# A recommendation tower's setup on one core: U, picks and V's first term in a new order, and a dense split in two parts

## What was changed

The vector engine makes nine one-hots before the first transposes, then all the others without first term matmuls between the picks; the sum of w1's rows comes ahead of the tables' split, and the small weights' sums come behind V. The tensor engine does U, then the five picks in a run, then V's nine first-term steps. The ring has nine one-hots instead of seven, and the temporary buffers share one tensor. The dense split is in two parts, the first (top1d and 128 of 1024 columns) behind V, the second behind the second tile's products. Of U's transfers of each stage, the scalar engine issues the first two and SyncE the others. Each table is loaded in two transfers (112 and 13 partitions), the small inputs in two pieces, of which the first comes before the tables. Fourteen matmuls on zeros run on TensorE before U.

```diff
-RING = 7
+TABLE_PARTS = ((0, 112), (112, PICK_ROWS))
+RING = 9
 BEFORE_V = 3
-V_AFTER = ((0, 1), (2, 3), (4, 5), (6, 7), (8,))
+ACT_PARTS = 2
+FIRST_DENSE = P
+WARM = 14
...
+FIRST = [("w1a", 2 * P), ("w1b", 2 * P), ("mult", VN), ("minus", 4), ("numbers", SLICES)]
+SMALL = [("zmult", 2), ("z1a", 2 * H), ("z1b", 2 * H), ("xa", 2 * H), ("xb", 2 * H), ("cin_b", 2)]
...
-        pick_bank = [([z_bank, m_bank] + near)[i % 4] for i in range(n_pick)]
+        pick_bank = [(z_bank, m_bank, near[1])[i % 3] for i in range(n_pick)]
...  sync
+            sp.dma_start(first_all[:], io["first"]).then_inc(first_loaded, 16)
             for i in range(n_pick):
-                sp.dma_start(table[:, i * SLICES:(i + 1) * SLICES, :],
-                             tables[PICK0 + i].rearrange("(p s) k -> p s k", s=SLICES)).then_inc(table_loaded, 16)
+                for p0, p1 in TABLE_PARTS:
+                    sp.dma_start(table[p0:p1, i * SLICES:(i + 1) * SLICES, :],
+                                 tables[PICK0 + i].rearrange("(p s) k -> p s k", s=SLICES)[p0:p1]
+                                 ).then_inc(table_loaded, 16)
...
                 sp.wait_ge(pre_free, len(UQ) * (s + 1))
-                for p, a, b in UPARTS[s]:
...
-                    sp.dma_start(dst, src).then_inc(u_written[s % 4], 16)
+                for n in range(ACT_PARTS, len(UPARTS[s])):
+                    sp.dma_start(*u_part(s, n)).then_inc(u_written[s % 4], 16)
...  vector
+            dve.wait_ge(first_loaded, 16)
+            nc.vector.tensor_tensor(small["w1a"], small["w1a"], small["w1b"], ALU.add).then_inc(w1r_ready, 1)
+
-            dve.wait_ge(table_loaded, 16 * n_pick)
+            dve.wait_ge(table_loaded, 16 * n_pick * len(TABLE_PARTS))
...
-                if n == 0:
-                    dve.wait_ge(pick_ready, n_pick if s else 3)
+                if s and n == 0:
+                    dve.wait_ge(pick_ready, n_pick)
...
-            for i in range(n_pick):
-                make_hot(i)
+            make_hots(0, RING)
             turn(0, 0)
             bring_near(0, 0)
+            make_hots(RING, n_pick * SLICES)
             turn(0, 1)
             turn(0, 2)
+            products(0, 0, 0)
             bring_near(0, 1)
-            for h in range(2):
-                for g in range(4):
-                    products(0, g, h)
-
-            split_dense()
+            for g in range(1, 4):
+                products(0, g, 0)
+            for g in range(4):
+                products(0, g, 1)
...  (V's sums and products stand here, as before)
+            dve.wait_ge(small_loaded, 16)
+            nc.vector.tensor_tensor(small["z1a"], small["z1a"], small["z1b"], ALU.add).then_inc(zw_ready, 1)
...
+            dve.wait_ge(dense_loaded, 32)
+            split(0, dense[1], high[1], part[1][:], 1)
+            split_batch(1, 0, FIRST_DENSE)
...
+                if n == 1:
+                    split_batch(2, FIRST_DENSE, B)
...  scalar
+                act.wait_ge(pre_free, n)
+                for part in range(ACT_PARTS):
+                    act.dma_start(*u_part(s, part)).then_inc(u_written[s % 4], 16)
+
+            take_pick(0)
+            act.wait_ge(preset, 1)
+            fill_mov(0, 0, True)
+            take_pick(1)
+            fill_mov(0, 1, True)
+            for i in range(2, n_pick):
                 take_pick(i)
-                for v in V_AFTER[i]:
-                    take_v(v)
+            take_v(0)
+            act.wait_ge(pick_ready, n_pick)
+            fill_mov(0, 0, False)
+            for v in range(1, len(VSTEPS)):
+                take_v(v)
             for bk in range(4):
                 act.sem_inc(tps_free[bk], 1)
-            act.wait_ge(preset, 1)
-            act.wait_ge(zw_ready, 3)
-            act.wait_ge(pick_ready, n_pick)
-            for h in range(2):
-                fill_mov(0, h, True)
-                fill_mov(0, h, False)
+            fill_mov(0, 1, False)
...  tensor
+            pe.wait_ge(zeroed, 1)
+            for _ in range(WARM):
+                nc.tensor.matmul(m_bank[:, 0:H], zero[:], zero[:], start=True, stop=True)
             pe.wait_ge(w1f_ready, 1)
...
             for i in range(n_pick):
                 pick(i)
-                if i == 0:
-                    pe.wait_ge(w1r_ready, 1)
-                for v in V_AFTER[i]:
-                    first_v(v)
+            pe.wait_ge(w1r_ready, 1)
+            for v in range(len(VSTEPS)):
+                first_v(v)
...  (mlp)
-                if n == 0:
-                    pe.wait_ge(dense_ready, 1)
+                if n < 2:
+                    pe.wait_ge(dense_ready, 2 + n)
```

More of the change, by code:

```diff
@@ L176, in build @@
         prod = [sb(f"prod{n}", [P, U_HALF, len(ROWS)]) for n in range(2)]
-        tmem = [sb(f"T{n}", [P, TPAIR * P]) for n in range(2)]
-        T = [m[:].rearrange("r (c b) -> r c b", b=P) for m in tmem]
+        tmem = sb("T", [P, 2 * TPAIR * P])
+        T = [tmem[:, n * TPAIR * P:(n + 1) * TPAIR * P].rearrange("r (c b) -> r c b", b=P) for n in range(2)]
         TP = [sb(f"TP{n}", [P, len(PAIRED), P]) for n in range(2)]
-        hot = tmem[0][:, 0:RING * B // 2].bitcast(BF16).rearrange("p (s b) -> p s b", b=B)
-        table = tmem[1][0:PICK_ROWS, 0:n_pick * SLICES * K].rearrange("p (s k) -> p s k", k=K)
-        parts = tmem[1][0:PICK_ROWS, n_pick * SLICES * K:n_pick * SLICES * K * 5 // 2].bitcast(BF16).rearrange(
+        hot = tmem[:, 0:RING * B // 2].bitcast(BF16).rearrange("p (s b) -> p s b", b=B)
+        spread = tmem[0:PICK_ROWS, RING * B // 2:]
+        table = spread[:, 0:n_pick * SLICES * K].rearrange("p (s k) -> p s k", k=K)
+        parts = spread[:, n_pick * SLICES * K:n_pick * SLICES * K * 5 // 2].bitcast(BF16).rearrange(
             "p (s t k) -> p s t k", t=3, k=K)
@@ L202, in build @@
         part = [sb("dense_part", [P, B], BF16), sb("top1d_part", [P, N1], BF16)]
-        zero = sb("zero", [F, H])
+        zero = sb("zero", [P, H])
+        first_all = sb("first", [P, sum(w for _, w in FIRST)])
         small_all = sb("small", [P, sum(w for _, w in SMALL)])
@@ L209, in build @@
         small = {}
-        for whole, names in ((small_all, SMALL), (top_all, TOP)):
+        for whole, names in ((first_all, FIRST), (small_all, SMALL), (top_all, TOP)):
             at = 0
@@ L253, in build @@
         w2_loaded = [sem(f"w2_loaded{n}") for n in range(2)]
+        first_loaded = sem("first_loaded")
         small_loaded = sem("small_loaded")
@@ L297, in build, with u_part @@
         WRITES = [sum(len(UPARTS[s]) for s in range(b, len(USTAGES), 4)) for b in range(4)]
+        def u_part(s, n):
+            g, r0, _ = USTAGES[s]
+            p, a, b = UPARTS[s][n]
+            row, j = (g * HALF + p) * HALF, a - p * F
+            dst = udram[row:row + HALF, j * H:(j + b - a) * H].rearrange("q (j h) -> j q h", h=H)
+            return dst, stage[s % 4][a - r0:b - r0, :].rearrange("j (q h) -> j q h", h=H)
         @block.sync
@@ L305, in _ @@
                 sp.dma_start(w2[:, cols], io["w2"][:, cols]).then_inc(w2_loaded[g], 16)
+            sp.dma_start(first_all[:], io["first"]).then_inc(first_loaded, 16)
             for i in range(n_pick):
-                sp.dma_start(table[:, i * SLICES:(i + 1) * SLICES, :],
-                             tables[PICK0 + i].rearrange("(p s) k -> p s k", s=SLICES)).then_inc(table_loaded, 16)
+                for p0, p1 in TABLE_PARTS:
+                    sp.dma_start(table[p0:p1, i * SLICES:(i + 1) * SLICES, :],
+                                 tables[PICK0 + i].rearrange("(p s) k -> p s k", s=SLICES)[p0:p1]
+                                 ).then_inc(table_loaded, 16)
             sp.dma_start(idx1[:], io["idx1"]).then_inc(idx_loaded[1], 16)
-            sp.dma_start(small_all[:], io["small"]).then_inc(small_loaded, 16)
             sp.dma_start(vidx[:], io["vidx"]).then_inc(vidx_loaded, 16)
             sp.wait_ge(zeroed, 1)
-            sp.dma_start(udram[UROWS:UROWS + 1, :].rearrange("o (j h) -> (o j) h", h=H), zero[:]
+            sp.dma_start(udram[UROWS:UROWS + 1, :].rearrange("o (j h) -> (o j) h", h=H), zero[0:F, :]
                          ).then_inc(uzero_written, 16)
-            for s, (g, r0, _) in enumerate(USTAGES):
+            sp.dma_start(small_all[:], io["small"]).then_inc(small_loaded, 16)
+            for s in range(len(USTAGES)):
                 sp.wait_ge(pre_free, len(UQ) * (s + 1))
-                for p, a, b in UPARTS[s]:
-                    row, j = (g * HALF + p) * HALF, a - p * F
-                    dst = udram[row:row + HALF, j * H:(j + b - a) * H].rearrange("q (j h) -> j q h", h=H)
-                    src = stage[s % 4][a - r0:b - r0, :].rearrange("j (q h) -> j q h", h=H)
-                    sp.dma_start(dst, src).then_inc(u_written[s % 4], 16)
+                for n in range(ACT_PARTS, len(UPARTS[s])):
+                    sp.dma_start(*u_part(s, n)).then_inc(u_written[s % 4], 16)
             sp.wait_ge(hot_ready, n_pick * SLICES)
```

(81 more changed lines are left out.)

## The program it belongs to

```python
def _cin_layer(x_prev, x0, W, b):
    return jnp.einsum('bik,bjk,hij->bhk', x_prev, x0, W) + b[None, :, None]
...
e = jnp.stack([tbl_0[ids[:, 0]], tbl_1[ids[:, 1]], ..., tbl_25[ids[:, 25]]], axis=1)   # 1024 x 26 x 32
x1 = _cin_layer(e, e, W1, b1)           # 128 x 26 x 26 weights
x2 = _cin_layer(x1, e, W2, b2)          # 128 x 128 x 26 weights
z = jnp.sum(jnp.concatenate([x1, x2], axis=1), axis=-1)                                # 1024 x 256
h = jnp.concatenate([z, dense_ctx], axis=1)                                            # 1024 x 272
h = jnp.maximum(h @ W_top1 + b_top1, 0.0)
h = jnp.maximum(h @ W_top2 + b_top2, 0.0)
y = h @ W_top3                          # 1024 x 1
```

## Where the time went without the edit

| | us |
|---|---|
| median of 3 runs (294.46 to 297.07) | 294.52 |
| profiled execution | 294.55 |
| its span | 292.7 |
| TensorE (PE) busy | 264.5 (90%) |
| VectorE (DVE) busy | 157.9 (54%) |
| ScalarE (ACT) busy | 159.9 (55%) |
| GpSimd (POOL) busy | 178.3 (61%) |

### One profiled run, no edit

The page is one execution under the profiler, slowest core; times in us unless marked ns, Lnnn a source line. Parts: engine busy times, 40 slices in busy tenths (PEclk is TensorE's granted clock), DMA queues, the critical chain, the costliest instruction groups (busy, mean ns, idle before and its releaser), DMA issues.

```text
span 292.7 us, 6400 instructions
## 1 busy us (share of the span) xinstructions
PE 264.5 (90%) x2450; PEld 240.1 (82%) x2450; DVE 157.9 (54%) x611; ACT 159.9 (55%) x496; POOL 178.3 (61%) x176
## 2 busy tenths in 40 slices
PE   0999999299259999999999999999999999999996
PEld 0444766299259999999999999999999999999995
DVE  7039967949999958326902962294249307800000
ACT  3263443856104857286657647673857276656603
POOL 4778716778897777777777777777777760000000
PEclk9999999779887999999999999999999999999999
DMA  7997765980100001100200020011001100100010
GB/s 234 259 290 205 203 164 190 388 333 9 29 6 17 13 14 24 29 15 16 37 16 12 15 37 17 15 20 33 15 12 29 25 17 0 27 0 2 0 26 1
DMA packets 20425, 20.45 MB, mean 70 GB/s; under 512 B 3889, under 2 KB 18848, under 8 KB 19627
## 3 DMA queue, kind: packets, MB, share of 16 engines
q1 hardware_dynamic: 14277, 11.35, 14.1%
q0 software_dynamic: 5952, 7.35, 9.3%
q10 hardware_dynamic: 166, 1.35, 1.4%
HBM read 14.81 MB, written 5.22 MB: 68 GB/s over the span
## 4 chain that ended last, share of the span: by engine, by line
PE 72%; DMA 9%; ACT 8%; DVE 6%; SPq 2%; issue 2%; DVEq 0%; ACTq 0%
PE tps L783 35%; PE z_bank L802 19%; DMA w<-in_top1d 5%; PE tps L832 4%; DVE V L552 3%; ACT mov L601 3%; PE tps L755 3%; PE tps L731 3%; ACT late L645 3%; DMA w<-in_w 2%; DMA udram<-scratch 2%; PE near L745 2%; PE z_bank L745 2%; SPq L324 2%; PE m_bank L850 1%
## 5 line engine op out<-in xcount | busy, mean ns | idle before, releaser
L355 POOL DMA_INDIRECT rows<-in_tbl,idx x168 | 174.0, 1036 | 53.5 <-issue 50.9
L783 PE MATMUL tps<-mov,prod 128*127 128x112 f32 (+1 forms) x1024 | 119.1, 278 | 6.7 <-DVE prod L482 6.0
L783 PEld LDWEIGHTS tps<-mov,prod 128*127 128x127 f32 (+1 forms) x1024 | 116.4, 194 | 10.2 <-issue 8.1
L621 ACT COPY T<-tps 127x272 f32<-127x272 f32 (+1 forms) x128 | 46.1, 365 | 39.6 <-PE tps L783 33.9
L802 PE MATMUL z_bank<-T,V 127*128 127x128 f32 (+1 forms) x464 | 56.7, 285 | 8.9 <-DVE V L554 5.6
L802 PEld LDWEIGHTS z_bank<-T,V 127*128 127x128 f32 (+1 forms) x464 | 55.4, 200 | 9.2 <-issue 9.2
L601 ACT COPY mov<-emb 32x208 f32<-32x208 f32 x128 | 47.6, 372 | 15.7 <-DVE emb L449 14.3
L490 DVE TENSOR_TENSOR prod<-near,emb 128x32 f32<-128x32 f32 (+4 forms) x320 | 39.8, 194 | 0.0
L482 DVE TENSOR_TENSOR prod<-near,emb 128x640 f32<-128x640 f32 (+4 forms) x80 | 38.3, 516 | 0.0
L497 DVE TENSOR_TENSOR prod<-near,emb 128x208 f32<-128x208 f32 (+1 forms) x64 | 16.8, 263 | 37.5 <-PE tps L783 37.1
L449 DVE STREAM_TRANSPOSE emb<-rows 128x448 f32<-128x448 f32 (+2 forms) x24 | 13.5, 603 | 36.0 <-DMA rows<-in_tbl,idx 36.0
(11 more groups left out here) (59 smaller groups left out, 171.9 us busy)
## 6 DMA issues: line engine op xcount, KB each, us to landing
udram<-scratch SPq DMA_DIRECT2D x22, 169.0 KB
rows<-in_tbl,idx POOLq DMA_INDIRECT x168, 2.3
w<-in_w SPq DMA_DIRECT2D x2, 832.0 KB, 6.8
late<-pids_dram ACTq DMA_DIRECT2D x1, 1280.0 KB, 10.5
late<-in_top SPq DMA_DIRECT2D x1, 1028.0 KB, 11.6
small<-in_small SPq DMA_DIRECT2D x1, 793.5 KB, 12.8
cross<-T SPq DMA_DIRECT2D x8, 84.5 KB
T<-in_tbl SPq DMA_DIRECT2D x5, 125.0 KB
```

The source lines that it names most:

```text
L355: nc.gpsimd.indirect_dma_start(out=rows[par][:, f * K:(f + 1) * K], out_offset=None, in_=tables[f], in_offset=bass.IndirectOffsetOnAxis(ap ...
L621: last = nc.scalar.copy(dst[:, :, :, u0:u0 + EVAC], src)
L783: last = nc.tensor.matmul(tps[bk][0:RN[c], v * w:(v + 1) * w], prod[h][:, u, R0[c]:R0[c] + RN[c]], mov[h][:, u, :, :], start=True, stop=True)
```

## Forecast, written ahead of the run

The matrix engine bounds everything after 105 us, so only setup and the first batch tile can give time; the second tile starts about 14 us earlier, 294.5 - 14 = 280.5 us, range 276 to 287.

## Measured

Run time went down by 4.4%.

The changed kernel takes 282.13 us (median of 4 runs, 281.33 to 282.65) against 294.49 us: the ratio is 0.9561, with a 95% interval of 0.951 to 0.9612. The profiled execution took 282.65 us, its span is 280.8 us.

The account below looks back on a forecast made before the run.

Parts of the forecast that it names:

- products would start near 44 us and V's sums between 54 and 57: VectorE, first tile: products start near 44 us instead of 51.35, so V's 15.5 us start near 54 to 57.
- V would be ready near 71, and the first tile's matmuls run from 52.5 to 68: V ready near 71 us instead of 87.4; on TensorE, 16.6 us of first-tile matmuls start near 52.5, end near 68.
- The sum: Whole kernel: second tile and everything behind it shift by about 14 us, so 294.5 - 14 = 280.5 us.
- U's transfers, issued by two engines, would let V's gathers go at some 41 us: V's gathers, issued from 44.9 us on when U's last transfer lands, would be issued at some 41 us.
- 5.5 us of VectorE's work behind V would be all that is taken back, and the second tile start near 84: Small weights' sums (2 us) and first split part (about 3.5) precede second tile's products; it starts near 84, not 98.2.
- ScalarE might block on its transfer issues, the way to 299 us: Twelve issues of up to 3.2 us put U's end and picks some 18 us later; slower by over 1%: 0.03.

## Looking back

### Why the prediction was right, and where its terms were off

**The main cause: V no longer waits for the dense load and its split, and this together with the earlier picks makes V ready 18.0 us sooner.** V's end went from 87.44 to 69.42 us. VectorE used to end the first tile's products near 61.5 us, stand 3.9 us for the dense inputs and split them until 72.0; V's sums now follow the products at once, which is 10.5 us. The products start 8.3 us earlier (43.07 instead of 51.35) and take 0.8 us longer. 10.5 + 8.3 - 0.8 = 18.0. With the whole split put back ahead of V, and all else changed, the kernel took 292.11 us against 293.91 before, so 1.8 us were left; with the split moved alone it took 287.95, a gain of 6.0. The whole change gained 12.4 us. The sum of the two is 7.8, because sooner products are worth little while V waits for a load that is not issued until 51.4 us: with the split put back VectorE stood 8.2 us for it.

**That products would start near 44 us and V's sums between 54 and 57: right, by two errors that cancel.** Measured 43.07 and 53.98. The forecast had the one-hots start 2 us earlier and run with hardly a stop. They started 7.9 us earlier (19.20 instead of 27.11), since the tables' split on VectorE could begin at 13.68 instead of 19.60 and the small weights' sums no longer stood before them; but after nine of them VectorE stood 5.94 us for the gathered rows of the first transposes. The place on the time axis was right with some luck. The picks in a run matter for it: with V's first-term matmuls back between them V's sums began at 57.7 us and the time was 284.23 us. What the order of the loads, the larger ring and the matmuls on zeros give was not tried by itself.

**That V would be ready near 71, and the first tile's matmuls run from 52.5 to 68: right, a little cautious.** Measured 69.4, and 51.5 to 65.9. The sum took 16.6 us for these matmuls from the trace before; they took 14.4, since the idle 6 us ahead of them, which had left them a granted clock of 0.50 between 56 and 60 us, were gone.

**That U's transfers, issued by two engines, would let V's gathers go at some 41 us: right in one trace, hidden in the other.** They went at 40.88 us in a repeat of the changed kernel, when U's last transfer landed, against 44.86 before; in the first trace a gather held up on GpSimd kept them until 45.6. Neither bound V: its sums followed the products without a wait in both. That two issuing engines are the reason was not tried by itself, as U's matmuls also began earlier.

**That 5.5 us of VectorE's work behind V would be all that is taken back, and the second tile start near 84: the step that was mis-sized.** The second tile started at 86.30 us, 84.70 in the repeat. The forecast's own positions, V ready near 71 and the second tile near 84, leave 13 us between the two, 2.2 more than the 10.8 before; with the whole 5.5 us taken back the gain would have been 16.4 - 5.5 = 10.9 us and not 14. Measured were 16.9 us behind V's end (15.0 in the repeat), so 6.1 were taken back.

The top layers started 9.7 us behind V's end instead of 6.7. These 3.0 us come from the small weights' sums and the first part of the split (5.2 us, until 74.6), passed on through ScalarE, whose copies for the second tile wait for the transpose behind the split and stand ahead of taking z; before, TensorE had V's last matmuls to do meanwhile. With the whole split put back ahead of V, and the small sums still behind it, the top layers started 6.2 us and the second tile 10.2 us behind V's end, so the delay is the split's.

The other 3.1 us lie between the top layers' start and the second tile (7.16 instead of 4.06). Of these 2.7 are the clock: TensorE had almost nothing to do for 5 us, the granted clock from 79 to 86 us was 0.55 (mostly the lower level, 1.2 GHz), its first 16 matmuls took 3.78 us instead of 2.05, and all of the top layers 6.7 instead of 4.0. The last 0.4 is the wait for the products, whose rows came late. In the repeat the clock cost 1.3 us and the rows nothing. The forecast had neither the clock nor the rows; that V was ready 1.6 us sooner than forecast made up for part of it: 14 us forecast, 12.4 measured.

The Trainium skill says, in "TensorE: Matmul & The Clock Gate", section "What's actually happening", that the throttled state is the default and activity lifts it; by that rule idle time is paid for twice, and the trace agrees, with 0.55 behind the idle stretch.

**That mending ScalarE's order would be enough: tried, and no gain is shown.** With z taken ahead of the copies the kernel took 285.06 us, against 282.55 beside it without that edit. In its one trace, the slowest of four executions, the top layers ran at full clock, 5.5 us behind V's end instead of 9.7, and the second tile still started 17.0 us behind it. It waited for its products, and they for the split on VectorE and for rows that came late. The low clock moved with the idle time. So in the first trace of the changed kernel the 16.9 us have two near-equal paths: the top layers, which end at 85.9 us, and the products, which are ready at 86.2. In the repeat, where the rows were in time, the products were ready 1.5 us before the second tile started, and the top layers held it, with ScalarE's copies that stand behind them. Whether z first gains then was not seen.

**That ScalarE might block on its transfer issues, the way to 299 us: it did not.** Its 12 issues took 0.34 us in the median, 1.30 at most, and U's last copy began at 29.0 us, against 30.3 before. Twelve issues of 3.2 us would be 38 us; the forecast put them at 18 us later without working that out.

### What to carry to other kernels

Ask of a load whose buffer comes free late what waits for it in program order: here an engine that had other work stood for it, and moving that work ahead gained 6.0 us by itself, more than the 3.9 us of the wait. Two changes on one path are not priced one by one; speeding up what comes before a wait gives little until the wait is gone (1.8 us here, against 6.4 on top of the other change). When a path is shortened, look behind its end for work that now becomes serial and for idle time on TensorE, and add what the lower clock makes of the matmuls that follow.

### What the runs showed of the hardware

A GpSimd gather can be held until an unbroken run of VectorE operations ends. In the changed kernel VectorE made 31 one-hots (int16 to bf16, 0.40 us each) from 30.34 to 42.69 us, and a gather's instruction that began at 33.62 ended at 42.81, 9.19 us instead of 0.94. The same was seen when ScalarE took z ahead of its copies (10.78 us, ended at 44.74, the run at 44.62) and with V's first term between the picks (4.05 us, ended at 40.86, that stretch of the run at 40.74): in all three the end comes 0.12 us behind the run's. That VectorE's run is the cause rests on these three ends; with four pauses of 0.70 us in the run the longest row gather in it took 1.28 us, but so it did in the changed kernel's repeat, which had no pauses.

The Trainium skill, in "SBUF — State Buffer", section "Who interferes with whom", names a mechanism that fits: VectorE in its faster modes and GpSimd share a port pair that one of them holds for a whole instruction, so that the other blocks. Another section there, "A bandwidth-pool intuition that's wrong (but worth ruling out)", has the blocked one end some 115 ns behind VectorE's operation; the 0.12 us here agree. In these traces the hold spans some 23, 26 and 10 operations, not one, and it is irregular: in two traces with a like unbroken run of 31, the repeat and the one with the split put back, the row gathers in it took at most 1.28 us. What decides between the two stays open.

A second slowdown is regular. While VectorE made V's float32 sums and products, with both inputs in SBUF, each gather's instruction took 2.02 to 2.73 us in the changed kernel and 2.02 to 3.02 us in the kernel before, against 0.94 us ahead of and behind them.
